# A graph layer with four instead of three dense node groups, each counted in three turns instead of six

## The diff under test

A fourth group becomes dense, so 21 groups instead of 22 are gathered. All dense groups now take two windows per gap, which before only the first one did; the order of turns, computed from these constants, has three window turns ahead of each dense group where the second and third had six. The total stays at 25 turns. The deviation of a group on ScalarE moves to the head of the turn, the normalisation on VectorE from the second gap to the first, and the store of the output from the third gap to the second. Scratch areas move to make room for more spans.

```diff
-DENSE = 3
+DENSE = 4
...
-FIRST_SLOTS, SLOTS = (2, 2, 2, 2), (1, 1, 1, 1)
+FIRST_SLOTS, SLOTS = (2, 2, 2, 2), (2, 2, 2, 2)
...
             def turn(n, g, g1=None, g2=None, t=None, ...):        # ScalarE
+                if g2 is not None:
+                    deviation(n - 2)
                 load_xt(n, g)
                 if batches:
                     load_batch(k, batches[0])
                 if g1 is not None:
                     load_xn(n - 1, g1)
-                if g2 is not None:
-                    deviation(n - 2)
...
-                    if j == 2 and g2 is not None:
+                    if j == 1 and g2 is not None:
                         store(n - 2, g2)
...
                     windows_at(w, wins, j)                        # VectorE
-                    if j == 1 and back >= 2:
+                    if j == 0 and back >= 2:
                         normalise(n - 2)
```

More of the change, by code:

```diff
@@ L215, in gnn_kernel @@
         counts = flat_a[0:QP, 7400:7400 + 2 * TILES + 2 * SPANS + 1]
-        dst_i = flat_a[:, 4200:4200 + CHUNK_COLS].bitcast(i32)
-        row = flat_a[0:1, 2500:2500 + 10 * 160].rearrange("p (r c) -> p r c", r=10)
-        row_i = flat_a[0:1, 6144:6144 + 160].bitcast(i32)
+        dst_i = flat_a[:, 5200:5200 + CHUNK_COLS].bitcast(i32)
+        row = flat_a[0:1, 3200:3200 + 10 * 200].rearrange("p (r c) -> p r c", r=10)
+        row_i = flat_a[0:1, 6800:6800 + 200].bitcast(i32)
         tile_end = flat_a[:, 11400:11400 + TILES]
```

## The computation

```python
# x [6250, 256], 200000 edges (src, dst), dst sorted: dst = int(6250 * u**2), u uniform
agg = segment_sum(x[src], dst, 6250)
h = relu(agg @ W_rel + b_rel + x @ W_root)            # 512 wide
i, f, g, o = split(h @ W_ih.T + b_ih + b_hh, 4)       # 512 wide each, f is not used
c = sigmoid(i) * tanh(g)
x = layernorm(x + (sigmoid(o) * tanh(c)) @ W_fc + b_fc)
```

## The kernel as it stood

| | |
|---|---|
| median of 3 runs | 2186.58 us (2186.19 to 2201.77) |
| profiled execution | 2184.89 us, span 2183.1 us |
| PE busy | 1533.6 us, 70% |
| PE weight load busy | 1200.9 us, 55% |
| VectorE busy | 765.9 us, 35% |
| ScalarE busy | 390.6 us, 18% |
| GpSimd busy | 1132.5 us, 52% |
| granted TensorE clock, mean | 0.85 |

### Profiler output for the unedited kernel

One profiled execution on the slowest core, in us unless ns is written; L12 is line 12 of the kernel. 1 busy time (PEld: TensorE's weight loads), 2 busy tenths in 40 slices (PEclk: granted clock), 3 DMA queues, 4 the chain that ended last, 5 costly groups with the idle time before them and its releaser, 6 DMA issues. The chain is left out here.

```text
span 2183.1 us, 30403 instructions
## 1 busy us (share of the span) xinstructions
PE 1533.6 (70%) x6531; PEld 1200.9 (55%) x6532; DVE 765.9 (35%) x1604; ACT 390.6 (18%) x720; POOL 1132.5 (52%) x1324
## 2 busy tenths in 40 slices
PE   0244355456585968678677677999767878789998
PEld 0022134234474746556456455877656656678887
DVE  8645243234321212333233342222433334332232
ACT  0000001011120112122122122112222222221233
POOL 3727635536646555555755654755335565544620
PEclk9996557667797979889788888999889889889999
DMA  7725534435556655545645644865344554545720
GB/s 261 307 62 166 157 97 137 142 97 164 165 164 212 185 157 153 146 125 160 185 132 157 172 137 139 242 205 162 97 116 141 147 164 137 156 140 183 219 82 19
DMA packets 133162, 337.92 MB, mean 155 GB/s; under 512 B 18527, under 2 KB 63228, under 8 KB 131430
## 3 DMA queue, kind: packets, MB, share of 16 engines
q0 software_dynamic: 82880, 271.65, 42.8%
q10 hardware_dynamic: 46248, 48.38, 7.2%
q1 hardware_dynamic: 3936, 16.62, 2.0%
HBM read 317.37 MB, written 19.20 MB: 154 GB/s over the span
## 5 line engine op out<-in xcount | busy, mean ns | idle before, releaser
L353 POOL DMA_INDIRECT rows<-x_parts,idx x1036 | 1033.8, 998 | 917.2 <-issue 898.3
L486 PE MATMUL ps_blk<-cell,wih_sb 128*128 128x250 f32 x2400 | 553.6, 387 | 33.7 <-issue 26.7
L486 PEld LDWEIGHTS ps_blk<-cell,wih_sb 128*128 128x128 f32 x2400 | 467.2, 197 | 104.1 <-issue 37.3
L425 PE MATMUL ps_agg<-rows,onehot 128*125 x1204 | 396.0, 480 | 151.6 <-issue 113.4
L425 PEld LDWEIGHTS ps_agg<-rows,onehot 128*125 128x125 f32 x1204 | 262.4, 224 | 249.4 <-issue 195.0
L827 DVE SCALAR_TENSOR_TENSOR onehot<-iota_f,tile_first,dst_u 128x500 f32 x301 | 223.2, 743 | 342.1 <-issue 143.8
L614 ACT ACTIVATE cell<-ps_blk,bg_sb 128x250 f32<-128x250 f32 x300 | 138.3, 468 | 874.3 <-remote 424.0
L400 PE MATMUL ps_win<-hot_key,hot_lo 128*128 x656 | 118.3, 305 | 182.4 <-issue 113.6
L813 DVE TENSOR_SCALAR rel<-key,span_key x213 | 53.4, 251 | 456.3 <-issue 314.7
L400 PEld LDWEIGHTS ps_win<-hot_key,hot_lo 128*128 x656 | 65.2, 99 | 232.1 <-issue 211.5
L818 DVE TENSOR_TENSOR hot_key<-iota_h,rel 128x980 f16 x213 | 141.4, 664 | 9.5 <-issue 9.3
(11 more groups left out here) (113 smaller groups left out, 775.2 us busy)
## 6 DMA issues: line engine op xcount, KB each, us to landing
hot_key<-in_xb ACTq DMA_DIRECT2D x21, 896.0 KB
rows<-x_parts,idx POOLq DMA_INDIRECT x1036
x_t<-in_xT ACTq DMA_DIRECT2D x25, 250.0 KB
x_n<-in_x ACTq DMA_DIRECT2D x25, 250.0 KB
out<-y ACTq DMA_DIRECT2D x25, 250.0 KB
x_parts<-rows SPq DMA_DIRECT2D x6, 1024.0 KB, 4.2
rows<-in_x ACTq DMA_DIRECT2D x8, 512.0 KB, 10.7
x_parts<-wih_sb SPq DMA_DIRECT2D x2, 1024.0 KB, 3.8
```

Of the source, the lines that this page charges most:

```text
L353: g.indirect_dma_start(rows_f[:, k * QC + j, :], None, x_parts, bass.IndirectOffsetOnAxis(ap=idx[:, k, j:j + 1], axis=0)).then_inc(landed[ ...
L425: ins = mm(o, onehot[:, hot * QC + j, 0:TN], rows[:, ds(slot + j, 1), :].squeeze(1), start=(first and j == 0), stop=False)
L486: last = mm(o, wih_sb[:, k, col:col + P], h_t[:, k, :], start=(k == 0), stop=(k == KH - 1))
```

## Measured

New time over old: 1.0328, so slower.

The change made the kernel slower: 2264.88 us median (2250.53 to 2281.41, 10 runs) against 2192.04 us, a ratio of 1.0328 with a 95% interval of 1.0293 to 1.0362. The profiled execution took 2266.28 us, its span is 2264.5 us.

A forecast was written before the change was run, and what follows sets the result against it. TensorE's program order was taken to set the pace past the first turns; its busy sum of about +38 us, plus idle time between per-gap (together -12) and per-window (together +138), gave 2225 us, range 2120 to 2310 us.

The forecast's parts named there:

- the +38 us: TensorE's busy sum: product 43, 25 windows 29, clearing and closing 10, less 44 us of summing matmuls.
- the sum paid per gap (-12): Idle time around windows paid per gap: the 50 later windows' 200 us fall to 150 even with 25 more; together -12 us.
- the sum paid per window (+138): Idle time around windows paid at 4 us each: 25 more windows cost 100 us, together +138 us.
- Two windows to a gap: Packing in the window turns: idle time expected between per window and per gap, nearer to per gap.
- the idle term of the sum: TensorE's idle time around windows, 68 us for 17 windows or 4 us each, added to the busy sum.
- The second window of a gap: In a packed gap it must wait for VectorE again, pairs of hot matrices being only four deep; no separate size given.
- TensorE's order of work: Past the first turns TensorE's program order sets the pace; most of GpSimd's 917 us idle is waiting for ring places.
- The fourth group: Made dense: adds a product of 43 us and 25 windows, removes 84 gathers and 44 us of summing; TensorE about +38 us.
- The earlier normalisation and store: Moving both to earlier gaps of the turn was to be worth a few us.
- The forecast faster ending: Gathers pace early turns; 84 fewer at 1.9 us save 160 us, half comes through: about 2110 us; over 1% faster, 0.33.

## Afterwards

### Why the prediction was right in its direction and wrong in its reasons

The main cause of the loss is the packing of two windows into a gap, not the fourth dense group: three dense groups with two windows per gap took 2257.3 us against 2191.5 us, a ratio of 1.0269, and the whole change has 1.0328. It does not come from the gathers either: with half of them left out, the packing alone brought 1700.6 to 1761.1 us, 0.7744 and 0.8123 of the kernel before that was timed beside each. There a turn without windows took 42 us, one with four windows 53 us and one with eight 79 us, so the price of a window rose from 2.8 to 4.6 us.

Two things make up that price in the traces. TensorE's sequencer looks up each span in a table before it can issue its matmuls. For the first window of a gap this runs under the gate products of 5.3 us; for the second nothing is left to cover it, and TensorE stood still for 1.20 and 1.41 us before its two spans while their hot matrices lay ready. And TensorE, which idled 14.7 us of the 79 us turn, had a mean granted clock of 0.85 there instead of 1.00, so the same matmuls took longer: over the two whole executions with half of the gathers they kept TensorE busy 1448.7 us packed and 1412.6 us unpacked. No run takes TensorE's look-up out, so this reading comes from the traces alone. A run that took the look-up off VectorE for the second and third group brought the packing's price from 2.7% to 1.2%; by what way is open, since even with VectorE's look-up in place 98 of 100 pairs were ready before TensorE came to ask.

- The forecast was 2225 us, slower. The direction was right and the measured 2264.9 us lay in the range, but the step was +73 us and not +38 us. That it came as near is partly luck: the +38 us stand a third of the way from the sum paid per gap (-12) to the sum paid per window (+138), and by the same weighting the packing of the 50 later windows (200 us of idle time per window, 100 per gap) should have saved some 67 us and the fourth group cost some 105. The runs show +66 us for the packing and, with the old order of normalisation and store, a ratio that rises only from 1.0269 to 1.0320 for the group.
- Two windows to a gap were to lower the idle time, as it was taken to be paid mostly per gap: this is the step that failed, and the idle term of the sum with it, which came to about nothing where the packing alone cost +66 us. The idle time per window did fall, from 4 to 3.4 us between the two stretches that were compared, but that count leaves out that the window matmuls themselves became longer, 37 us for 200 where 136 took 20 us, at a mean granted clock of 0.79 instead of 0.88. It also leaves out that the windows left a part of the turns bare, and that these are not free of waiting: with all gathers three plain turns of the packed kernel took about 58 us each, with half of them 42 us.
- The second window of a gap was to wait for VectorE again, as the pairs of hot matrices are only four deep. The place was right, the engine was not: in the change 148 of the 150 spans after the first group had their pair ready before TensorE's sequencer came to wait for it, and the other two held it 1.7 us in all. The gap's second window waits for TensorE's own look-up.
- TensorE's order of work was to set the pace, with GpSimd waiting for a free place: half of this was wrong. With half of the gathers left out and every matmul kept, the kernel before fell to 1700.6 us, 491 us for 504 gathers. A gather is worth about 1 us of the end here, even though GpSimd is busy only 52% of the span.
- The fourth group was to cost TensorE +38 us: it cost 61 us of busy time, 42 for the product and 50 for the counting, less 33 for sums. At the end almost nothing of it is seen with all gathers (1.0320 for four groups in the old order, 1.0269 for three, intervals overlapping). With half of the gathers the same group costs 128 us, 1889.5 against 1761.1 us. That fits with the 84 gathers which it takes away paying for it, but no run separates this.
- The earlier normalisation and store were to be worth a few us: putting them back gave 1.0320 instead of 1.0328, no difference.
- The forecast faster ending, 84 fewer gathers of which half comes through, was not absurd: a gather is worth about 1 us. What it left out is the packing.

One rival was not tried, the code itself. The window turns are no longer a loop over the same code, and more code is loaded: 65 and 46 packets on the two instruction queues for three groups packed, 58 and 40 before. The larger packets took about 1.1 us each (0.2% of 16 engines over 2269 us is 73 us for 65), so the 13 more are by this estimate some 14 us of packet time if every one were waited for, not 66; what passes before a packet starts is not in it.

The Trainium skill's page "Runtime: NRT & Kernel Launch", section "Instruction fetch mechanics", says that a taken branch to code outside the small window that is loaded forces a fetch before execution goes on. The counts of instruction packets, 98 before, 111 packed and 145 with the change, agree that more is fetched; no run here isolates what such a fetch costs.

### What to carry to other kernels

Work that is put into a gap is hidden only as long as every engine's register work for it fits under what stands ahead, that of the engine which does the work included: here two look-ups ran under 5.3 us of gate products, and the next two did not. When an engine waits and the profile names another, compare the end of what it needs with the time at which its own sequencer comes to ask. Before the idle time of a stretch is divided by gaps or by items, change the packing alone in one run; and before an engine is called off the path because it idles, take half of its work away and look at the end.

### What the hardware showed unexpectedly

In stretches with gathers running, register instructions of TensorE's and VectorE's sequencers take about 0.70 us each instead of 0.04 to 0.3 us. The chain of waits of the change, between 1403 and 1416 us, shows VectorE's sequencer (DVEq) on the same lines (start, length, what), first at its usual pace and then in such a stretch:

```profile
1407.55 0.31 DVEq L803
...
1408.17 0.27 DVEq L804
...
1411.84 0.71 DVEq L803
1412.58 0.72 DVEq L804
1413.30 0.71 DVEq L808
1414.02 0.70 issue
1414.74 0.69 issue
1415.45 0.09 DVEq L813
```

The timeline of the same stretch shows TensorE at the second window of a gap, with a pair of hot matrices ready since 1410.61 us, and 4.27 us of waiting where the gap read above had 1.20:

```profile
1409.95 0.66 DVE L818 TENSOR_TENSOR hot_key<-iota_h,rel 128x980 f16 x1
...
1411.05 0.27 PE L387 MATMUL ps_tr<-zero_bf 128*128 128x245 bf16 x1
1415.59 0.70 PE L400 MATMUL ps_tr<-hot_key,hot_lo 128*128 x3 [4.27 <-issue]
```

Counted over the trace of the kernel before, stretches with register instructions of 685 to 740 ns on TensorE (joined where they lie less than 2 us apart) add up to 316 us; with half of the gathers, to 21 us. In this example the last gather before a pause ended at 1413.96 us and the slow stretch 1.5 us later. It is likely a good part of what a gather costs here. What it is was not tried, and no run separates it from the gathers' own pace.
